# A four-stage graph network on one core: the identity products on TensorE taken out

## The chip, the cores and the metric

One NeuronCore of one Trainium2 chip runs the whole program in one launch. The metric is the device time in microseconds (us); lower is better. Three runs of the kernel before gave 1476.87, 1479.22 and 1480.15 us, median 1479.22.

## The reference, cut to what matters

625 nodes with 256 features each pass through four stages; each stage adds a graph layer and then a mixture of experts to the residual `x`, both fed by a layer norm of `x`:

```
x = x + L0_gnn(layernorm(x))   # 3 layers of dot-product attention over 20000 edges, 4 heads of 64
x = x + L0_ffn(layernorm(x))   # 8 experts, 2 per node, hidden 1024, gelu
x = x + L1_gnn(layernorm(x))   # graph attention with additive scores, 4 heads of 64
x = x + L1_ffn(layernorm(x))   # 8 experts, 2 per node, hidden 1024
x = x + L2_gnn(layernorm(x))   # graph attention with additive scores, 8 heads of 32
x = x + L2_ffn(layernorm(x))   # 2 experts for all nodes, hidden 512
x = x + L3_gnn(layernorm(x))   # 2-layer network with batch norm, then a graph convolution
x = x + L3_ffn(layernorm(x))   # 8 experts, 2 per node, hidden 682, silu gate
```

The identity products feed nothing of this: their results land in PSUM columns that later products overwrite.

## The kernel before, in words

Each engine has its own hand-written instruction stream (`block.sync`, `block.gpsimd`, `block.tensor`, `block.scalar`, `block.vector`), and semaphores tie them together. Within an engine the order is the order of the text. The 625 nodes are 5 tiles of 125 rows. All products in question are in float32, and one product with a float32 operand is two matmul instructions in the trace.

TensorE's stream goes like this. First it counts the edges into a 625 x 625 table (line 559). `turn` (L531) waits for a layer norm of VectorE and transposes it, ten transposes, and ScalarE copies the result to `XT`. Then comes L0: `l0_project` (L538 for queries and keys, L637 for values), and `attention` with `scored=True`, three times, the first two in a hardware loop with a `turn` and the next `l0_project` behind each.

`attention` runs over units, one unit being one tile and one head: 20 units in each L0 layer and in L1, 40 in L2. In step k TensorE issues `score(k)` (L587, only in L0, operands of 64 rows), `turn_probs(k-2)` (L596, five transposes) and `mix(k-3)` (L605, ten instructions). Between them VectorE adds the logarithm of the edge counts and takes the maximum (L1219, L1222), ScalarE takes the exponential (L939) and copies the transposed probabilities (L946). In L1 and L2 (`gat`) the scores are sums that VectorE and GpSimd form (L1547, L1552, L475, L487), so TensorE has only the transposes and the mix. The order of one step in TensorE's stream:

```
for k in range(units + 3):
    if scored and k < units:
        score(k)
    # identity products stood here
    if 2 <= k <= units + 1:
        turn_probs(k - 2)
    if k >= 3:
        mix(k - 3)
```

`score(k)` waits for the maximum of unit k-2, `turn_probs(k)` for the exponential of unit k and the copy of unit k-1, `mix(k)` for its copy.

`route` (L660) gives the expert logits, VectorE chooses two experts a node and lays the nodes out in blocks of 128 (L1357 to L1439; `blocks_known` is raised at L1405, just ahead of L1407), with three small products on TensorE in between (L691 to L695). `sparse_experts` then adds the bias (L706), gathers a block's nodes (L719, L724), runs the first layer (L757), the second (L771) and scatters the result (L735). L2's experts work on all nodes (L538 again, and L678), with the mean of the logits from L831. L3's graph layer is L538, L869 and L877.

The helper `keep_warm(bank, n)` (L546) issues n products of the 128 x 128 identity with itself into PSUM columns that are not in use. Its calls stand ahead of the wait in `turn` (0 to 64 products), ahead of `route` (5), ahead of the rank products (12) and the bias products (20) of `sparse_experts`, ahead of L2's experts (30), ahead of `l0_project` (4 and 20), and within `attention`: in L0 6 products in each of the steps 0, 1 and 2 and none later; in L1 and L2 16, 6 and 6 in the first three steps, and then 2 a step in L1, 1 and 2 in turn in L2.

Of the kernel before, what the change touches and what calls it, by code (L numbers as in the profile page):

```python
# [89 lines left out]
def graph_network(nc, a, out):  # L90
    with ExitStack() as ctx:
        def sb(name, shape, dt=F32):
            return ctx.enter_context(nc.sbuf_tensor(name, shape, dt))

        def sem(name):
            return ctx.enter_context(nc.semaphore(name))
# [3 lines left out]
        Z = sb("Z", [R, T, D])  # L100
# [27 lines left out]
        ident = sb("ident", [P, P])  # L128
# [83 lines left out]
        PS = ctx.enter_context(nc.psum_tensor("PS", [P, 8, 512], F32))  # L212
# [45 lines left out]
        ln_out = sem("ln_out")  # L258
# [71 lines left out]
        LN = {k: i for i, k in enumerate(["l0g", "l0f", "l1g", "l1f", "l1n", "l2g", "l2o", "l2f", "l2p", "l3g", "l3f"])}  # L330
        TURN = {k: i for i, k in enumerate(["l0_0", "l0_1", "l0_2", "l0f", "l1g", "l1f", "l2g", "l2f", "l3g", "l3f"])}
# [190 lines left out]

        @block.tensor
        def _(pe):
            def turn(src, n, wait, value, warm=0):

                keep_warm(PS[:, 0, 0:128], warm)
                pe.wait_ge(wait, value)
                for c in range(KC):
                    for t in range(T):  # L530
                        last = pe.transpose(H5[c][:, t, 0:R], src[:, t, c * 128:(c + 1) * 128], ident[0:R, 0:R])  # L531
                    last.then_inc(turned, 1)
# [6 lines left out]
                                         start=(c == 0), stop=(c == len(lhs) - 1))  # L539
                last.then_inc(done, 1)  # L540


            def keep_warm(bank, n):

                for _ in range(n):
                    pe.matmul(bank, ident[:, :], ident[:, :], start=True, stop=True)  # L546

            pe.sem_inc(onehot_free, RING)
            for g in range(GROUPS):
                for b in range(GROUP):  # L550
# [3 lines left out]
                    for t in range(T):  # L554
                        k = g * T + t
# [22 lines left out]
            def attention(ubase, tbase, heads, dh, scored):  # L578
                units = T * heads

                def score(k):
                    t, h = divmod(k, heads)
                    if k >= 2:
                        pe.wait_ge(masked, ubase + (k - 1))
                    r = slice(dh * (h % 2), dh * (h % 2) + dh)
                    for lo, w in SPLITS:
                        last = pe.matmul(H[k % 2][0:R, lo:lo + w], QT[r, h // 2, t * R:(t + 1) * R],  # L587
                                         KT[r, h // 2, lo:lo + w], start=True, stop=True)
                    last.then_inc(score_ready, 1)

                def turn_probs(k):
                    pe.wait_ge(prob, ubase + (k + 1))
                    if k >= 1:
                        pe.wait_ge(probT, ubase + k)
                    for s in range(T):
                        last = pe.transpose(G5[0:R, s, 0:R], PR[:, k % 2, s * R:(s + 1) * R], ident[0:R, 0:R])  # L596
                    last.then_inc(prob_turned, 1)

                def mix(k):
                    t, h = divmod(k, heads)  # L600
                    pe.wait_ge(probT, ubase + (k + 1))
                    if h == 0 and t >= 2:
                        pe.wait_ge(tile_out, tbase + (t - 1))
                    for s in range(T):
                        last = pe.matmul(Y[t % 2][0:R, h * dh:(h + 1) * dh], PT[:, k % 2, s, :],  # L605
                                         VS[:, s, h * dh:(h + 1) * dh], start=(s == 0), stop=(s == T - 1))
                    last.then_inc(mixed, 1)

                for k in range(units + 3):
                    if scored and k < units:  # L610
                        score(k)

                    if scored:
                        keep_warm(PS[:, 4, 256:384], 6 if k <= 2 else 0)
                    elif k <= 2:
                        keep_warm(PS[:, 0, 0:128], 16 if k == 0 else 6)
                    else:
                        keep_warm(PS[:, 0, 0:128], 2 - k % 2 if heads == 8 else 2)
                    if 2 <= k <= units + 1:
                        turn_probs(k - 2)  # L620
                    if k >= 3:
                        mix(k - 3)

            def l0_project(i):
                pe.wait_ge(xt_ready, 2 * i + 2)
                pe.wait_ge(in_graph_w, 32 * i + 32)
                for j in range(4):
                    if j >= 2:
                        pe.wait_ge(qk_done, 4 * i + (j - 1))
                    q, m = divmod(j, 2)  # L630
                    wide(H[j % 2], [GQK[:, q, c, m * 128:(m + 1) * 128] for c in range(KC)],
                         [XT[:, c, :] for c in range(KC)], P, qk_ready)
                for t in range(T):
                    if t >= 2:
                        pe.wait_ge(vs_done, T * i + (t - 1))
                    for c in range(KC):
                        last = pe.matmul(Y[t % 2][0:R, :], XT[:, c, t * R:(t + 1) * R], GVS[:, c, :],  # L637
                                         start=(c == 0), stop=(c == KC - 1))
                    last.then_inc(vs_ready, 1)
                pe.wait_ge(qk_done, 4 * i + 4)  # L640
                pe.wait_ge(vs_done, T * i + T)

            turn(Z, 0, ln_out, LN["l0g"] + 1)
            keep_warm(PS[:, 7, 0:128], 4)
            l0_project(0)
            turn_counts()
            with pe.Fori(0, LAYERS - 1) as i:
                attention(20 * i, T * i, 4, 64, True)
                turn(Z, i + 1, tile_out, T * i + T)
                keep_warm(PS[:, 4, 256:384], 20)  # L650
                l0_project(i + 1)
            attention(20 * (LAYERS - 1), T * (LAYERS - 1), 4, 64, True)

            def route(k, n):
                keep_warm(PS[:, 7, 0:128], 5)
                pe.wait_ge(xt_ready, 2 * n + 2)
                pe.wait_ge(in_small, 64)
                for t in range(T):
                    for c in range(KC):
                        last = pe.matmul(G1[0:R, t * 8:t * 8 + 8], XT[:, c, t * R:(t + 1) * R], wr[:, k, c, :],  # L660
                                         start=(c == 0), stop=(c == KC - 1))
                last.then_inc(logits, 1)
# [19 lines left out]
            def sparse_experts(name):  # L682
# [2 lines left out]
                hid = HID3 if name == "l3" else HID01  # L685
                n1 = 682 if name == "l3" else 1024

                keep_warm(PS[:, 3, 0:128], 12)
                pe.wait_ge(selected, q + 1)
                pe.wait_ge(route_consts, 11)  # L690
                pe.matmul(G0[0:R, 0:T * 8], before[:, :], SEL[:, :, :].rearrange("p t e -> p (t e)"),  # L691
                          start=True, stop=False, skip_group_check=True)
                pe.matmul(G0[0:R, 8:T * 8], ones[:, 0:R], UPTO[:, 0:T - 1, :].rearrange("p t e -> p (t e)"),
                          start=False, stop=True, skip_group_check=True)
                pe.matmul(G0[:, 64:72], ones[:, :], UPTO[:, T - 1, :], start=True, stop=True).then_inc(ranked, 1)  # L695

                if name != "l3":
# [1 line left out]
                    for t in range(T):  # L699
                        last = pe.transpose(H5[0][0:EXPERTS, t, 0:R], WD[:, t, :], ident[0:R, 0:R])  # L700
                    last.then_inc(wt_ready, 1)
                keep_warm(PS[:, 3, 0:128], 20)
                pe.wait_ge(wt_done, q + 1 if name != "l3" else 4)
                pe.wait_ge(blocks_known, q + 1)
                for t in range(T):
# [70 lines left out]

                token_blocks(pe, block_of_tokens)

            turn(Z, TURN["l0f"], ln_out, LN["l0f"] + 1, 30)
            route(0, TURN["l0f"])  # L780
            sparse_experts("l0")

            def gat(name, n, w, wload, qbase, vbase, esbase):
# [29 lines left out]
                pe.wait_ge(vs_done, vbase + T)  # L813
                pe.wait_ge(es_done, esbase + heads)
                attention(UNITS[name], TILES[name], heads, dh, False)

            turn(Z, TURN["l1g"], ln_out, LN["l1g"] + 1, 40)
            gat("l1", TURN["l1g"], GQK[:, 0, :, :], 112, 12, 15, 0)

            turn(Z, TURN["l1f"], ln_out, LN["l1f"] + 1, 24)  # L820
            route(1, TURN["l1f"])
            sparse_experts("l1")

            turn(Z, TURN["l2g"], ln_out, LN["l2g"] + 1, 40)
            gat("l2", TURN["l2g"], GQK[:, 1, :, :], 144, 14, 20, 4)

            turn(Z, TURN["l2f"], ln_out, LN["l2f"] + 1, 64)
            route(2, TURN["l2f"])
            pe.wait_ge(logits_sb, 1)
            for t in range(T):  # L830
                last = pe.matmul(G0[0:R, 0:8], mean_of[:, :], LG[:, t, :], start=(t == 0), stop=(t == T - 1))  # L831
            last.then_inc(mean_logits, 1)
            keep_warm(PS[:, 3, 0:128], 30)
            for s in range(2):
                experts(s)
            pe.wait_ge(routed, 3)
# [9 lines left out]
            for t in range(T):  # L846
                for k in range(T):
                    last = pe.matmul(G0[0:R, t:t + 1], CT[:, k, t * R:(t + 1) * R], ones[:, 0:1],
                                     start=(k == 0), stop=(k == T - 1))
            last.then_inc(deg_ready, 1)  # L850


            turn(Z, TURN["l3g"], ln_out, LN["l3g"] + 1, 30)
            pe.wait_ge(xt_ready, 2 * TURN["l3g"] + 2)
            pe.wait_ge(in_graph_w, 160)
            for m in range(KC):
# [8 lines left out]
            for t in range(T):  # L865
                if t >= 2:
                    pe.wait_ge(vs_done, 25 + t - 1)
                for c in range(KC):
                    last = pe.matmul(Y[t % 2][0:R, 0:D], QT[:, c, t * R:(t + 1) * R], GVS[:, c, 0:D],  # L869
                                     start=(c == 0), stop=(c == KC - 1))  # L870
                last.then_inc(vs_ready, 1)
            pe.wait_ge(vs_done, 25 + T)
            for t in range(T):
                if t >= 2:
                    pe.wait_ge(tile_out, 25 + t - 1)
                for s in range(T):
                    last = pe.matmul(Y[t % 2][0:R, 0:D], CT[:, s, t * R:(t + 1) * R], VS[:, s, 0:D],  # L877
                                     start=(s == 0), stop=(s == T - 1))
                last.then_inc(mixed, 1)

            turn(Z, TURN["l3f"], ln_out, LN["l3f"] + 1, 24)
            route(3, TURN["l3f"])
            sparse_experts("l3")


# [898 lines left out]
```

## Time and profile before

| | |
|---|---|
| median of three runs | 1479.22 us |
| the profiled execution | 1478.15 us |
| its span, first to last instruction | 1476.5 us |
| mean granted TensorE clock in it | 0.914 |
| TensorE matmul busy, of the span | 1391.4 us, 94% |
| VectorE / ScalarE / GpSimd busy | 692.3 / 462.1 / 152.4 us |
| chain that ended last, by engine | PE 81%, DVE 11%, issue 4%, ACT 2% |

PE is TensorE, DVE is VectorE, ACT is ScalarE, POOL is GpSimd. Times of rows are counted from the span's start. The granted clock is a share of 2.4 GHz: 1.00 is 2.4 GHz and 0.50 is 1.2 GHz, and a value between is a stretch that held both. The busy time of TensorE counts the identity products like any other.

### The profile page before, as it was taken

The numbers are of one execution on the slowest core, as the hardware profiler recorded it, in microseconds if no ns is written. First come the engines' busy times: TensorE is split into PE (matmuls) and PEld (weight loads), VectorE is DVE, ScalarE is ACT, GpSimd is POOL, SyncE is SP. The second block draws the span as 40 slices with busy tenths as digits, with TensorE's granted clock in tenths as the row PEclk, the third lists the DMA queues.
The fourth block names the chain that finished last, engine by engine and source line by source line (L and its number), as shares of the span: only waits on it lengthen the run. The fifth ranks groups of instructions, "written<-read, shape, count | busy, mean of one in ns | idle before, by whom it ended". The sixth has DMA issues, their size and how long they took to land.

```text
span 1476.5 us, 24266 instructions
## 1 busy us (share of the span) xinstructions
PE 1391.4 (94%) x9001; PEld 1243.1 (84%) x9001; DVE 692.3 (47%) x2029; ACT 462.1 (31%) x1053; POOL 152.4 (10%) x137
## 2 busy tenths in 40 slices
PE   7998999999989999988899999899999988999997
PEld 6996786777889999878799999789998767888886
DVE  8996342423443322379742322287534236443432
ACT  4555442433413222133223233165431110111111
POOL 3000000000000000067300000054310010000000
PEclk9999999999989999976989999895559989899998
DMA  3000000000036566000055664000001000545441
GB/s 95 2 1 23 7 1 28 0 0 8 1 130 214 203 204 212 9 15 1 1 200 201 203 224 143 1 1 1 1 1 58 1 15 1 212 173 185 170 175 70
DMA packets 18587, 117.74 MB, mean 80 GB/s; under 512 B 2477, under 2 KB 3457, under 8 KB 7507
## 3 DMA queue, kind: packets, MB, share of 16 engines
q1 hardware_dynamic: 17024, 110.64, 21.4%
q0 software_dynamic: 1488, 6.08, 1.5%
q8 instruction: 49, 0.80, 0.2%
q14 instruction: 26, 0.21, 0.0%
HBM read 116.08 MB, written 0.64 MB: 79 GB/s over the span
## 4 chain that ended last, share of the span: by engine, by line
PE 81%; DVE 11%; issue 4%; ACT 2%; POOL 1%; DMA 1%; SPq 0%; POOLq 0%; DVEq 0%; ACTq 0%
PE PS L757 16%; PE PS L771 11%; PE PS L605 8%; PE PS L546 8%; PE PS L559 7%; PE PS L587 5%; PE PS L596 5%; PE PS L719 5%; PE PS L735 4%; PE PS L538 4%; DVE KT L1552 3%; DVE C L1219 2%; PE PS L724 2%; PE PS L637 2%; PE PS L678 1%
## 5 line engine op out<-in xcount | busy, mean ns | idle before, releaser
L757 PEld LDWEIGHTS PS<-XB,WA 128*128 128x128 f32 (+1 forms) x1904 | 228.8, 191 | 13.9 <-issue 7.7
L757 PE MATMUL PS<-XB,WA 128*128 128x128 f32 (+1 forms) x1904 | 237.7, 284 | 2.6 <-ACT XB L1018 1.3
L546 PE MATMUL PS<-ident 128*128 128x128 f32 x1304 | 197.2, 310 | 1.7 <-ACT HT L1050 1.7
L546 PEld LDWEIGHTS PS<-ident 128*128 128x128 f32 x1304 | 181.6, 221 | 3.4 <-issue 2.4
L605 PE MATMUL PS<-VS,PT 125*125 125x64 f32 (+1 forms) x1200 | 179.8, 305 | 0.0
L605 PEld LDWEIGHTS PS<-VS,PT 125*125 125x125 f32 x1200 | 179.8, 234 | 0.0
L771 PE MATMUL PS<-WB,HT 128*128 128x256 f32 x748 | 175.1, 384 | 0.0
L771 PEld LDWEIGHTS PS<-WB,HT 128*128 128x128 f32 x748 | 136.8, 190 | 21.5 <-issue 5.6
L1033 ACT ACTIVATE HT<-PS,WA 128x128 f32<-128x128 f32 x272 | 85.3, 365 | 163.3 <-PE PS L757 163.3
L596 PE MATMUL PS<-ident,C 125*125 125x125 f32 x600 | 112.2, 328 | 18.2 <-ACT PT L946 18.0
L946 ACT ACTIVATE PT<-PS 125x625 f32<-125x625 f32 x120 | 82.5, 688 | 143.4 <-PE PS L596 143.4
L939 ACT ACTIVATE C<-C,nmx 125x625 f32<-125x625 f32 x120 | 97.1, 809 | 88.3 <-DVE nmx L1222 88.2
L559 PE MATMUL PS<-WB,WA 125*125 125x313 f16 x800 | 110.4, 301 | 9.9 <-DVE WA L1159 9.9
L559 PEld LDWEIGHTS PS<-WB,WA 125*125 125x125 f16 x800 | 108.2, 138 | 11.7 <-DVE WA L1159 10.7
L596 PEld LDWEIGHTS PS<-ident,C 125*125 125x125 f32 x600 | 94.1, 230 | 27.3 <-ACT C L939 18.2
L1219 DVE CUSTOM_DVE_ANT_0 C<-PS,LNC 125x625 f32<-125x625 f32 x60 | 48.5, 809 | 112.0 <-PE PS L587 112.0
L1492 DVE TENSOR_SCALAR SS<-iota_n,TI 128x625 fp32r<-128x625 f16 x51 | 27.9, 547 | 136.3 <-PE PS L735 136.3
L587 PE MATMUL PS<-KT,QT 64*125 64x512 f32 x240 | 80.7, 456 | 3.2 <-DVE VS L1230 2.3
L452 POOL TENSOR_TENSOR RS<-VE,half 125x5 f32<-125x5 f32 x11 | 15.2, 1385 | 627.8 <-DVE VE L1131 627.8
L587 PEld LDWEIGHTS PS<-KT,QT 64*125 64x125 f32 x240 | 39.9, 185 | 39.5 <-issue 35.4
L735 PE MATMUL PS<-YH,SS 128*125 128x256 f32 x255 | 66.9, 298 | 3.6 <-DVE YL L1450 3.6
L1552 DVE SCALAR_TENSOR_TENSOR KT<-HT,ED,XT 125x625 f32<-125x625 f32 x40 | 64.5, 1613 | 8.8 <-POOL XT L460 8.1
(277 smaller groups left out, 1704.7 us busy)
## 6 DMA issues: line engine op xcount, KB each, us to landing
WB<-in_l_w SPq DMA_DIRECT2D x34, 1024.0 KB
WA<-in_l_w SPq DMA_DIRECT2D x17, 1364.0 KB, 5.9
WA<-in_l_w SPq DMA_DIRECT2D x17, 1030.0 KB, 4.8
WA<-in_l_w SPq DMA_DIRECT2D x17, 1028.0 KB, 4.9
WB<-in_l_w SPq DMA_DIRECT2D x17, 640.0 KB
GQK<-in_l_wqk POOLq DMA_DIRECT2D x3, 512.0 KB, 3.9
GVS<-in_l_wvs POOLq DMA_DIRECT2D x3, 512.0 KB, 4.5
rows<-in_rows POOLq DMA_DIRECT2D x1, 1511.7 KB, 11.0
```

The source lines that it names most:

```text
L546: pe.matmul(bank, ident[:, :], ident[:, :], start=True, stop=True)
L559: last = pe.matmul(PS[0:R, k % 8, 0:HALF], OHD[:, b % RING, t * R:(t + 1) * R], OHS[:, b % RING, 0:HALF], start=(b == 0), stop=(b == GROUP ...
L587: last = pe.matmul(H[k % 2][0:R, lo:lo + w], QT[r, h // 2, t * R:(t + 1) * R], KT[r, h // 2, lo:lo + w], start=True, stop=True)
L596: last = pe.transpose(G5[0:R, s, 0:R], PR[:, k % 2, s * R:(s + 1) * R], ident[0:R, 0:R])
L605: last = pe.matmul(Y[t % 2][0:R, h * dh:(h + 1) * dh], PT[:, k % 2, s, :], VS[:, s, h * dh:(h + 1) * dh], start=(s == 0), stop=(s == T - 1))
L735: last = pe.matmul(OUT[t][0:R, :], SS[:, t * R:(t + 1) * R], part[:, :], start=False, stop=False, skip_group_check=True)
L757: last = pe.matmul(HB[j % 2][0:w, k * SLOTS:(k + 1) * SLOTS], WA[s][:, f * n1 + at:f * n1 + at + w], XB[:, s, f, :], start=(f == 0), stop= ...
L771: last = pe.matmul(YB[:, 0:D], HT[0:w, m, 0:SLOTS], WB[s][0:w, m * D:(m + 1) * D], start=(m == 0), stop=(m == len(hid) - 1))
L939: act.activation(PR[:, k % 2, :], SM[:, k % 2, :], ACT.Exp, bias=nmx[:, k % 2:k % 2 + 1], accum_out=den[:, t, h:h + 1]).then_inc(prob, 1)
L946: act.activation(PT[:, k % 2, :, :], G5[0:R, 0:T, 0:R], ACT.Copy).then_inc(probT, 1)
L1033: last = act.activation(HT[:, m, 0:SLOTS], HB[j % 2][:, k * SLOTS:(k + 1) * SLOTS], ACT.Gelu, bias=WA[s][:, 2048 + m:2049 + m])
L1552: v.scalar_tensor_tensor(SC[k % 2], HT[0:R, h, :], ED[:, t, h:h + 1], SLOPED[k % 2], ALU.add, ALU.max).then_inc(maxed, 1)
```

## The change

Every call of `keep_warm`, the helper and the `warm` argument of `turn` are taken out. Nothing else moves: all waits, all other products, the other four engines and all transfers are as before.

```diff
-            def turn(src, n, wait, value, warm=0):
-
-                keep_warm(PS[:, 0, 0:128], warm)
+            def turn(src, n, wait, value):
+
                 pe.wait_ge(wait, value)
...
-            def keep_warm(bank, n):
-
-                for _ in range(n):
-                    pe.matmul(bank, ident[:, :], ident[:, :], start=True, stop=True)
...
                     if scored and k < units:
                         score(k)
 
-                    if scored:
-                        keep_warm(PS[:, 4, 256:384], 6 if k <= 2 else 0)
-                    elif k <= 2:
-                        keep_warm(PS[:, 0, 0:128], 16 if k == 0 else 6)
-                    else:
-                        keep_warm(PS[:, 0, 0:128], 2 - k % 2 if heads == 8 else 2)
                     if 2 <= k <= units + 1:
                         turn_probs(k - 2)
...
             turn(Z, 0, ln_out, LN["l0g"] + 1)
-            keep_warm(PS[:, 7, 0:128], 4)
             l0_project(0)
...
                 turn(Z, i + 1, tile_out, T * i + T)
-                keep_warm(PS[:, 4, 256:384], 20)
                 l0_project(i + 1)
...
             def route(k, n):
-                keep_warm(PS[:, 7, 0:128], 5)
                 pe.wait_ge(xt_ready, 2 * n + 2)
...
-                keep_warm(PS[:, 3, 0:128], 12)
                 pe.wait_ge(selected, q + 1)
...
-                keep_warm(PS[:, 3, 0:128], 20)
                 pe.wait_ge(wt_done, q + 1 if name != "l3" else 4)
                 pe.wait_ge(blocks_known, q + 1)
...
-            turn(Z, TURN["l0f"], ln_out, LN["l0f"] + 1, 30)
+            turn(Z, TURN["l0f"], ln_out, LN["l0f"] + 1)
...
-            turn(Z, TURN["l1g"], ln_out, LN["l1g"] + 1, 40)
+            turn(Z, TURN["l1g"], ln_out, LN["l1g"] + 1)
...
-            turn(Z, TURN["l1f"], ln_out, LN["l1f"] + 1, 24)
+            turn(Z, TURN["l1f"], ln_out, LN["l1f"] + 1)
...
-            turn(Z, TURN["l2g"], ln_out, LN["l2g"] + 1, 40)
+            turn(Z, TURN["l2g"], ln_out, LN["l2g"] + 1)
...
-            turn(Z, TURN["l2f"], ln_out, LN["l2f"] + 1, 64)
+            turn(Z, TURN["l2f"], ln_out, LN["l2f"] + 1)
...
-            keep_warm(PS[:, 3, 0:128], 30)
             for s in range(2):
                 experts(s)
...
-            turn(Z, TURN["l3g"], ln_out, LN["l3g"] + 1, 30)
+            turn(Z, TURN["l3g"], ln_out, LN["l3g"] + 1)
...
-            turn(Z, TURN["l3f"], ln_out, LN["l3f"] + 1, 24)
+            turn(Z, TURN["l3f"], ln_out, LN["l3f"] + 1)
```

## Rows read from the trace of the kernel before

**Rows 1.** The page: the span, and the group of the identity products.

```profile
span 1476.5 us, 24266 instructions
...
L546 PE MATMUL PS<-ident 128*128 128x128 f32 x1304 | 197.2, 310 | 1.7 <-ACT HT L1050 1.7
```

**Rows 2.** Chain that ended last, starts of L0's layers: start us, us, what.

```profile
148.74 1.30 PE PS L587 x4
...
157.15 0.55 PE PS L596 x5
...
240.99 1.30 PE PS L587 x4
...
252.62 0.55 PE PS L596 x5
...
336.20 1.32 PE PS L587 x4
...
344.63 0.55 PE PS L596 x5
```

**Rows 3.** Timeline, 209 to 257 us: the end of the first exponential of L0's second layer.

```profile
244.24 0.19 ACT L939 ACTIVATION_READ_ACCUMULATOR C<-C,nmx 125x1 f32 x1
```

**Rows 4.** Chain that ended last, one unit of L0 in its steady run.

```profile
257.45 0.74 PE PS L596 x5
258.19 1.04 PE PS L605 x10
259.23 1.25 PE PS L587 x4
```

**Rows 5.** Stretches: PE, PEld, DVE, ACT, POOL busy (count), granted clock, DMA, GB/s.

```profile
239.50:242.70 3.20, 1.95 (x9) 1.15 (x9) 0.92 (x2) 0.00 (x0) 1.11 (x2) 1.00 0.20 61
242.90:249.60 6.70, 6.70 (x25) 5.19 (x23) 1.51 (x6) 1.82 (x4) 0.00 (x0) 0.50 0.29 117
249.80:300.00 50.20, 50.20 (x312) 38.87 (x312) 18.85 (x60) 23.77 (x48) 0.00 (x0) 1.00 0.00 0
...
643.00:721.00 78.00, 63.77 (x401) 61.48 (x400) 71.81 (x114) 29.85 (x60) 58.71 (x37) 0.76 0.00 1
968.00:1000.00 32.00, 28.00 (x240) 26.71 (x238) 29.61 (x59) 23.78 (x47) 17.45 (x13) 1.00 0.01 2
1001.00:1106.00 105.00, 105.00 (x500) 105.00 (x500) 57.12 (x121) 48.12 (x92) 31.33 (x24) 0.50 0.00 1
```

**Rows 6.** Groups by line and shape, 1001 to 1106 us: the mix products of L2.

```profile
L605 PE MATMUL PS<-VS,PT 125*125 125x32 f32 x281 | 60.6, 382 | 0.0
```

**Rows 7.** Chain that ended last: score, transpose and mix in stretches of clock 0.50.

```profile
244.61 2.40 PE PS L587 x4
...
1002.40 1.05 PE PS L596 x5
1003.45 1.95 PE PS L605 x10
```

**Rows 8.** Chain that ended last: first expert products, in the run and after a wait.

```profile
446.21 3.72 PE PS L757 x32
...
753.80 5.93 PE PS L757 x32
```

**Rows 9.** Chain that ended last: route, gather, identity and bias products.

```profile
410.13 2.10 PE PS L660 x20
...
439.23 2.40 PE PS L719 x20
...
740.49 6.49 PE PS L546 x40
746.97 2.35 PE PS L706 x10
```

**Rows 10.** Timeline of VectorE, 741 to 752 us: its first work after raising `blocks_known`.

```profile
744.23 0.17 DVE L1407 TENSOR_SCALAR BASE<-BASE 128x8 f32<-128x8 f32 x1
```

## The prediction

> **What bounds the kernel.** I read the page first, for the size of the thing: 1304 instructions, 652 identity products, occupy TensorE for 197.2 of 1476.5 us [rows 1]. That is no saving yet, since most of them run while TensorE would wait. So I followed the chain that ended last for the places where identity products stand right ahead of a real product, and then asked for the granted clock in the stretches around each wait. Two facts decide. The first is that in L0's attention TensorE is the bound: in the steady run of a layer it is busy 50.20 of 50.20 us at 2.4 GHz with VectorE at 18.85 [rows 5], and a unit costs 0.74 + 1.04 + 1.25 = 3.03 us [rows 4], with no identity product in it. The second is what a fall to 1.2 GHz does. In L2's attention the clock is 1.00 from 968 to 1000 us and 0.50 from 1001 to 1106 us, and in that last stretch TensorE is busy 105.00 of 105.00 us and the clock does not return [rows 5]. At the start of L0's second layer there is a wait (1.95 of 3.20 us busy), then 6.7 us at 0.50 in which TensorE is busy without a break, and then 1.00 for the rest [rows 5]; what ran in those 6.7 us, besides two scores, was 24 instructions of the identity. The first and third layer's start held 2.4 GHz, also with 36 identity instructions among the first three scores.
>
> **The change part by part.** The sum is made against the profiled execution, 1478.15 us (span 1476.5 and 1.65 around it), which lies 1.07 below the median of the runs shown, 1479.22.
>
> (a) *Starts of L0's layers.* From the first score to the first transpose it takes 157.15 - 148.74 = 8.41, 252.62 - 240.99 = 11.63 and 344.63 - 336.20 = 8.43 us [rows 2]. Without identity products three scores of 1.25 follow one another, 3.7 us, and the first exponential is out 244.43 - 240.99 = 3.4 us after the first score [rows 3], so nothing else is late. Gain 4.7 + 7.9 + 4.7 = 17.3 us, if the clock holds.
>
> (b) *L2's attention.* 281 mix instructions, ten a unit, are 28 of the 40 units in 105 us, 3.75 each [rows 5, 6]. A unit's own work at 1.2 GHz is 1.05 + 1.95 = 3.00 [rows 7]; gain 28 x 0.75 = 21. The other 12 units ran in 33 us, 2.75 each, bounded by VectorE (29.61 of 32) at 2.4 GHz [rows 5]; with less on TensorE I take them at 1.2 GHz too: +3, and +1.5 to fill the pipeline. Net gain 16.5. The bounds: at 2.4 GHz throughout VectorE's 2.75 would rule, a gain of 28; if VectorE's and ScalarE's waits take over, 0. I take the value between, as TensorE was the bound in the stretch that counts.
>
> (c) *Work after a wait begins at 1.2 GHz.* The same 32 expert products take 3.72 in the run and 5.93 where they follow a wait [rows 8]: 2.2 us for a dense burst to get back to speed. Six bursts that began at 2.4 GHz would join these (two `l0_project`, the projections of L1 and L2, L2's experts, L3's first product): +13.2, with 0 and twice that as bounds. The expert loops behind L0, L1 and L3 pay it already.
>
> (d) *Short products on the way at 1.2 GHz.* Ten transposes of `turn` cost about 0.8 more (twice 1.05 against 0.74, and what no longer hides behind ScalarE's copy) in six stages: +4.8. Twenty route products of 2.10 [rows 9] grow by the ratio of the mix, 1.95 to 1.04 [rows 4, 7], by 1.85, in four stages: +7.4. L2's mean of the logits is half a route: +1.0.
>
> (e) *Identity products that end late.* In L1's experts they end at 746.97, and VectorE had raised `blocks_known` by 744.23: 2.7 late [rows 9, 10]; in L3's alike. There the bias (2.35) and gather (2.40) products at half speed cost some 2.3 and 2.0 more, net +1.6 twice, +3.2. At five other places I bound the delay by 0 and these 2.7 and take 5.6 in all: -5.6.
>
> (f) *L1's attention.* VectorE is busy 71.81 of 78 us [rows 5] over 20 units, 3.9 us a unit, and TensorE's 3.00 at 1.2 GHz stays under it, so its identity products cost nothing, and neither does losing them; if VectorE were faster than 3.00 a unit, TensorE would show. Only the drain grows: two transposes and three mixes, 2 x 0.31 + 3 x 0.91 = 3.3, less eight identity instructions of 0.15: +2.2. The 128 ahead of L2's `turn` and those ahead of the ranks lie under VectorE's norm and routing: 0.
>
> Sum: -17.3 - 16.5 + 13.2 + 13.2 + 3.2 - 5.6 + 2.2 = -7.6, that is 1470.6, **if L0's layers keep their clock**.
>
> (g) *If one does not.* The wait between `l0_project` and the first score stays, and the identity products that followed it go. If the clock falls there, the layer runs on its own products, and nothing in the rows brings 2.4 GHz back with such products alone: L2's transposes and mixes, the same two lines of code, stayed at 0.50 for 105 us [rows 5]. A unit then costs 2.40 + 1.05 + 1.95 = 5.40 [rows 7] in place of 3.03: 20 x 2.37 = 47.4, and three scores at 2.40 in place of 3.7 us take back 3.5 of (a). One layer: +50.9. Its bounds are 2.2 (a quick return as in (c)) and 51; I take the long one because the nearest row is L2's. The next `l0_project` is a dense burst and begins the next layer at 2.4 GHz, so each layer is a draw of its own.
>
> By the Trainium skill, "TensorE: Matmul & The Clock Gate", section "Part 1: The HAM clock gate", the throttled state is the default and sustained activity releases it. Taken at its word a busy TensorE would come back within any layer, and the sum would be some 1473 where one layer falls; the 105 busy microseconds at 0.50 [rows 5] do not agree.
>
> **The rivals.** How often does a start fall? Of three starts in the trace one did [rows 5], and it did with identity products close behind. I take one in three each: none 0.30, one 0.44, two 0.22, three 0.04.
>
> *None falls* (0.30): 1470.6, some 1472 against the median. This is the other side: the 43 or so us of waste in L2's attention and at L0's starts go, and only cold bursts are paid. It decides at one point, the granted clock in the first 10 us behind each `l0_project`. For it: two of three starts held, and three scores in a row leave no wait after the first. Against: the second fell. Its own range, from the bounds of (b), (c) and (e), is 1456 to 1490.
>
> *A layer falls and comes back* (0.07, taken from the falling cases): 1473 to 1476. For it only 242.9 to 249.6 [rows 5], where identity products ran; the skill's sentence above is this case.
>
> *Two or three fall* (0.19 and 0.04): 1470.6 + 101.8 = 1572 and 1623. The rows that give one give these.
>
> *The forecast, one falls* (0.40): 1470.6 + 50.9 = 1521.5, and 1.07 more for the median: **1522.5**.
>
> **How the numbers follow.** A measurement of this kernel can tell some 0.2%, 3 us. Faster by more than that: four fifths of "none" and a little of "comes back", 0.25. Within it: 0.06. Slower: the rest, 0.69. The range goes from 1460, the lower part of "none", to 1578, two falls with some spread; three falls and the low tail of "none" stay out. One fall alone would be 1503 to 1537, by (b) and (c).
>
> **What would show it.** In the new trace: no L546; in each L0 layer the granted clock either 1.00 or 0.50 from its first scores to its last mix, and units of 3.03 or 5.40 us; L2's attention at 0.50 throughout with units of 3.00, some 16 us shorter; `turn` and `route` at twice their time and the first dense burst behind each wait some 2 us longer; L1's attention unchanged but for its drain. I am wrong if the three layers keep 1.00 (then the time is near 1472), if a layer at 0.50 returns by itself, or if L2's attention is held by something other than TensorE.

## The result, and the profile after

Four runs of the changed kernel gave 1528.51, 1529.76, 1628.15 and 1825.42 us; four of the kernel before, on the same chip, gave 1476.87 to 1483.79, median 1479.68. The ratio is 1.033 [1.029, 1.037]: slower. It leaves out the two longest runs, which are over 1.5% above the fastest, and what sets them apart is a question of the experiments. The forecast was 1522.5, and the profiled execution took 1528.51.

The page of the changed kernel: span, busy time, and the granted clock in 40 slices. Behind it stands the same row of clocks of the kernel before.

```profile
span 1526.9 us, 21658 instructions
...
PE 1338.3 (88%) x7697; PEld 1170.5 (77%) x7697; DVE 692.4 (45%) x2029; ACT 463.2 (30%) x1053; POOL 151.9 (10%) x137
...
PEclk9999555998977999965559999855555958799998
```

```profile
PEclk9999999999989999976989999895559989899998
```

The identity products are gone (9001 matmuls less 1304 are 7697) and the other engines do what they did. TensorE is busy 1338.3 us, where 1391.4 less the 197.2 of [rows 1] would leave 1194: the instructions that are left take 144 us more. Before, the digit 5 stood in one place, L2's attention. Now it stands in four: L0's first layer (from 153 us), L1's attention (from 687 us), L2's attention (from 992 us, longer than before) and one slice at 1222 us, just ahead of L3's graph layer. The same stretches by window, with the columns of [rows 5]: the three layers of L0, L1's attention, L2's attention.

```profile
153.00:262.00 109.00, 107.61 (x373) 84.26 (x373) 22.95 (x75) 28.36 (x58) 0.00 (x0) 0.50 0.00 1
293.00:350.00 57.00, 56.33 (x366) 44.79 (x365) 22.24 (x73) 28.49 (x58) 0.00 (x0) 1.00 0.00 0
382.00:436.00 54.00, 54.00 (x347) 42.60 (x346) 24.91 (x78) 28.01 (x57) 0.00 (x0) 1.00 0.00 1
...
686.00:764.00 78.00, 64.89 (x291) 62.09 (x291) 70.44 (x113) 28.94 (x58) 56.91 (x36) 0.50 0.00 1
1011.00:1145.00 134.00, 126.08 (x599) 125.85 (x600) 92.78 (x184) 76.21 (x143) 53.70 (x40) 0.50 0.00 1
```

L0's first layer needs 109 us for 373 instructions, at half the clock at which the second runs 366 in 57 us. L1's attention has gone from 0.76 in [rows 5] to 0.50 and loses nothing in its units: VectorE, busy 70.44 of 78 us and 71.81 before, sets their pace. Where L0's first layer fell is in the timeline of TensorE (start us, us, line, shape, and the idle time before it with what ended it). L581 is L587 of before, L590 is L596, L599 is L605.

```profile
148.77 1.34 PE L581 MATMUL PS<-KT,QT 64*125 64x512 f32 x8 [0.96 <-ACT CT L967]
151.13 1.33 PE L581 MATMUL PS<-KT,QT 64*125 64x512 f32 x4 [1.02 <-DVE mx L1201]
152.38 0.81 PE L590 MATMUL PS<-ident,C 125*125 125x125 f32 x5
153.12 2.47 PE L581 MATMUL PS<-KT,QT 64*125 64x512 f32 x4
...
158.86 2.46 PE L581 MATMUL PS<-KT,QT 64*125 64x512 f32 x4
161.25 1.41 PE L590 MATMUL PS<-ident,C 125*125 125x125 f32 x5
162.46 2.20 PE L599 MATMUL PS<-VS,PT 125*125 125x64 f32 x10
164.59 2.07 PE L581 MATMUL PS<-KT,QT 64*125 64x512 f32 x2
```

Three things are to be seen. The first two scores, eight instructions, are done in 1.34 us, as long as four took before. Behind them TensorE waits 1.02 us, since the third score needs the maximum of the first. Two short pieces later the same score takes 2.47 in place of 1.25, and from there a unit costs 164.59 - 158.86 = 5.73 us, to the end of the layer. By the starts that is 2.39 for the score, 1.21 for the transposes and 2.13 for the mix; the durations in this view overlap at their ends and add up to more. Layer 3 runs as in [rows 4]; this is the chain that ended last, start, us, what:

```profile
393.54 1.04 PE PS L599 x10
394.58 1.26 PE PS L581 x4
395.84 0.74 PE PS L590 x5
```

In L2 the same chain holds nothing but transposes and mixes, and TensorE has no gap:

```profile
1023.63 1.21 PE PS L590 x5
1024.84 1.95 PE PS L599 x10
```

A unit is 1.21 + 1.95 = 3.16 us. The pieces behind waits, again from that chain: `l0_project`, route (L645), `turn` (L530), L1's projection (L776), bias (L689), gather (L702) and the first dense burst (L740), answering to [rows 8, 9].

```profile
267.76 11.28 PE PS L537 x32
...
447.59 4.38 PE PS L645 x20
...
654.24 2.36 PE PS L530 x10
...
657.37 6.72 PE PS L776 x20
...
790.65 4.59 PE PS L689 x10
795.24 4.46 PE PS L702 x20
801.66 5.54 PE PS L740 x32
```

Route went from 2.10 to 4.38, the bias from 2.35 to 4.59, the gather from 2.40 to 4.46. The table sets the start of the same product in both traces side by side, so that each line gives what one stretch cost or gained, up to the start of the next:

```
stretch                                                      us, after less before
counting, first turn, first project                                   0.0
first score to first transpose, L0 layers 1 / 2 / 3     -4.6 / -7.9 / -4.6
L0 layer 1, behind its first transposes                             +50.0
L0 layers 2 and 3, behind theirs                                      0
l0_project 2 and 3, keys and queries                         +2.6, +1.7
late identity products, ahead of four turns                  -5.7 in all
seven turns, with what hangs on them                  +0.9 to +1.1 each
routes (L0, L1, L2, L3)                           +2.1, +1.3, +2.1, +2.1
first projections of L1 and L2                               +2.1, +2.4
first product of L3, in two bursts                           +2.2, +1.4
L1 attention: first steps, drain                             -1.1, +2.8
L0, L1 and L3 experts, start                           +0.8, +1.6, +1.8
L1 experts, behind their start                                       -0.4
L2's mean of the logits; L2 experts' first products           +1.1, +0.7
L2 attention, from its projection to its first mix                   -1.2
L2 attention, from its first mix to the next turn                    -9.8
end of the program                                                  +50.4
```

### The profile page after: what moved, and what is told of

Same layout as the page of the kernel before. It is cut to its first block, busy times and chain, and to the rows that moved or that the text cites. A ratio compares the mean times of both kernels' runs of the same rounds, so it can differ in the third digit from the quotient of the medians.

```text
span 1526.9 us, 21658 instructions
## 1 busy us (share of the span) xinstructions
PE 1338.3 (88%) x7697; PEld 1170.5 (77%) x7697; DVE 692.4 (45%) x2029; ACT 463.2 (30%) x1053; POOL 151.9 (10%) x137
## 4 chain that ended last, share of the span: by engine, by line
PE 69%; issue 16%; DVE 10%; ACT 2%; POOL 2%; DMA 0%; POOLq 0%; SPq 0%; DVEq 0%; ACTq 0%
PE PS L740 15%; PE PS L754 11%; PE PS L599 7%; PE PS L553 7%; PE PS L702 5%; PE PS L537 4%; PE PS L590 4%; PE PS L718 4%; DVE KT L1534 2%; PE PS L707 2%; PE PS L581 2%; PE PS L625 1%; PE PS L645 1%; PE PS L663 1%; PE PS L530 1%
## 5 line engine op out<-in xcount | busy, mean ns | idle before, releaser
L740 PE MATMUL PS<-XB,WA 128*128 128x128 f32 (+1 forms) x1904 | 237.2, 283 | 2.6 <-ACT XB L1000 1.3
L740 PEld LDWEIGHTS PS<-XB,WA 128*128 128x128 f32 (+1 forms) x1904 | 228.2, 190 | 13.9 <-issue 7.7
L599 PEld LDWEIGHTS PS<-VS,PT 125*125 125x125 f32 x1200 | 224.1, 284 | 0.0
L599 PE MATMUL PS<-VS,PT 125*125 125x64 f32 (+1 forms) x1200 | 221.8, 352 | 0.0
L590 PE MATMUL PS<-ident,C 125*125 125x125 f32 x600 | 143.0, 392 | 29.2 <-ACT C L921 15.2
L590 PEld LDWEIGHTS PS<-ident,C 125*125 125x125 f32 x600 | 116.2, 279 | 40.1 <-issue 26.9
L581 PE MATMUL PS<-KT,QT 64*125 64x512 f32 (+1 forms) x240 | 95.0, 541 | 6.3 <-DVE mx L1201 3.1
L581 PEld LDWEIGHTS PS<-KT,QT 64*125 64x125 f32 x240 | 46.1, 221 | 50.2 <-issue 42.3
L530 PE MATMUL PS<-ident,Z 125*128 125x125 f32 x100 | 22.0, 401 | 58.9 <-DVE Z L1118 54.7
L1010 ACT ACTIVATE SG<-PS 128x128 f32<-128x128 f32 x102 | 28.3, 278 | 125.3 <-PE PS L740 125.3
```

The lines of the kernel that those rows point to most:

```text
L740: last = pe.matmul(HB[j % 2][0:w, k * SLOTS:(k + 1) * SLOTS], WA[s][:, f * n1 + at:f * n1 + at + w], XB[:, s, f, :], start=(f == 0), stop= ...
```

## The experiments

The runs of the kernel before that stand beside them had medians of 1479.94 us (for the first three experiments), 1480.66 (for the one on the attention's identity products alone and for the last) and 1477.57 (for the other four).

**The changed kernel again, nothing edited.** How often does it fall?

> The changed kernel once more, for the spread of its runs. Theory (each L0 layer either keeps 2.4 GHz or runs at 1.2 GHz to its last mix): times stand in steps of 50 us, near 1478 (no layer at 1.2 GHz), 1528 (one), 1578 (two) and 1628 (three), and in the profile each layer has units of 3.0 us at a granted clock of 1.00 or of 5.4 to 5.7 us at 0.50, with no layer that changes between its tenth unit and its last. Rival (a start at 1.2 GHz costs a few us and TensorE recovers by itself): the runs agree with each other within 1% and no layer holds 0.50 beyond its first 10 us.

Measured, 13 runs: seven from 1477.08 to 1480.09, five from 1528.38 to 1530.91, one of 1633.16. Nothing lies between. The mean granted clock of a whole run makes the same steps: 0.836 to 0.839 in the seven, 0.806 to 0.807 in the five, 0.752 in the last (and 0.754 and 0.641 in the 1628.15 and the 1825.42 us runs of the result). The profiled run is one of the five, with its fall in layer 1, as in the result; this is its window, and layers 2 and 3 stand at 1.00.

```profile
153.00:262.00 109.00, 107.61 (x372) 83.67 (x372) 24.05 (x77) 29.73 (x60) 0.00 (x0) 0.51 0.00 1
```

So the time has steps of 50 us: seven of seventeen runs without a fall, seven with one, none near 1578, where two would put it, two near 1630, where three would, and the one of 1825.42. The seven lowest stand at 0.999 [0.996, 1.002] of the kernel before: without a fall the change is worth nothing.

**Only the identity products at the starts of L0's layers put back.**

> The changed kernel with the 6 identity products in each of steps 0, 1 and 2 of L0's three layers put back, and no others. Theory: no layer falls for good, the 50 us go, the gain at the starts (4.6 + 7.9 + 4.6 us) goes too: 1528.5 - 50 + 17 = 1495, and all runs within 1%. Rival (the loss lies in the six bursts and in the short products outside L0's attention): 1528 or more, as those are not touched.

```diff
                     if scored and k < units:
                         score(k)
 
+                    if scored and k <= 2:
+                        keep_warm(PS[:, 4, 256:384], 6)
```

Five runs, 1494.59 to 1495.46: 1.010 [1.006, 1.013]. No run lost the 50 us, where ten of seventeen lost 50 or more without these 36 instructions a layer. The clock still fell in the profiled run, at the start of layer 1, right behind the first score, but it came back among the identity products (L545 identity, L586 score):

```profile
150.16 2.93 PE L545 MATMUL PS<-ident 128*128 128x128 f32 x12
153.02 1.57 PE L586 MATMUL PS<-KT,QT 64*125 64x512 f32 x4
```

```profile
150.20:153.40 3.20, 3.20 (x14) 2.98 (x14) 0.97 (x3) 0.91 (x2) 0.00 (x0) 0.50 0.00 0
153.60:218.00 64.40, 63.00 (x410) 50.15 (x408) 24.39 (x78) 29.02 (x58) 0.00 (x0) 1.00 0.00 1
```

So these products do not keep every start at 2.4 GHz; they bring it back, as in the second layer of the kernel before [rows 5]. Against the 1479.0 of the changed kernel without a fall they cost 16 us; (a) had 17.3.

**The changed kernel with each of the first scores made to wait.** The second and third score may go only when VectorE has the maximum of the one before. The third had to wait for the first maximum already, so this is one gap more, and the first two scores no longer run together.

> The changed kernel with scores 1 and 2 of each L0 layer made to wait for the maximum of the score before, so that TensorE waits twice more at each layer's start. Theory (the waits at the start decide, and the layer's own products do not bring 2.4 GHz back): all three layers at 0.50 from start to end in nearly every run, 1628 us, give or take 6 for the waits themselves. Rival (a fall is chance that the start has no part in): the same spread as the changed kernel, 1528 to 1628, and two more us a layer.

```diff
-                    if k >= 2:
+                    if k in (1, 2):
+                        pe.wait_ge(masked, ubase + k)
+                    elif k >= 2:
                         pe.wait_ge(masked, ubase + (k - 1))
```

Four runs, 1640.74 to 1646.94, median 1641.14: 1.110 [1.105, 1.115], and all three layers fall in the profile. Its timeline at the first start, TensorE (L583 is the score), and its first two layers by window:

```profile
148.73 1.30 PE L583 MATMUL PS<-KT,QT 64*125 64x512 f32 x4 [0.99 <-ACT CT L969]
151.09 1.33 PE L583 MATMUL PS<-KT,QT 64*125 64x512 f32 x4 [1.06 <-DVE mx L1203]
153.49 2.46 PE L583 MATMUL PS<-KT,QT 64*125 64x512 f32 x4 [1.07 <-DVE mx L1203]
```

```profile
153.50:263.10 109.60, 109.60 (x372) 84.98 (x372) 22.01 (x71) 29.03 (x58) 0.00 (x0) 0.50 0.00 1
296.00:415.00 119.00, 112.29 (x385) 87.04 (x383) 26.75 (x87) 30.11 (x61) 0.71 (x1) 0.50 0.00 2
```

With one more gap of a microsecond all three layers fell in the profile, and in all four runs by their times. In the first layer TensorE is then busy for 109.60 of 109.60 us, to the end of its last mix, and the clock stays at 0.50. The time is 13 us above the 1628 expected: from the first score to the last mix layer 1 takes 114.4 us here and 110.3 in the result's trace, 4.1 for the wait and the lost overlap where 2 had been allowed.

**The same, and one burst of identity products in the middle of a layer.** Does the low clock hold itself, or does something else hold it?

> e4 (forced falls) with 24 identity products in one run ahead of score 8 of each L0 layer. Theory (two states that each hold themselves): the clock comes back to 1.00 within the 24 products, some 8 us, and stays for the layer's last 12 units, 2.7 us less each: 1641 - 3 x (12 x 2.7 - 8) = 1568 us. Rival (the products of the attention themselves pull the clock down to 0.50): it falls again soon after the burst, and the time is e4's plus 3 x 8, some 1665 us.

```diff
+                    if k == 8:
+                        keep_warm(PS[:, 0, 0:128], 24)
```

1554.23 and 1556.29, ratio 1.051. Timeline of TensorE around the burst (L545), and windows of the first layer ahead of and behind it:

```profile
182.33 1.41 PE L599 MATMUL PS<-ident,C 125*125 125x125 f32 x5
183.54 2.20 PE L608 MATMUL PS<-VS,PT 125*125 125x64 f32 x10
185.54 7.79 PE L545 MATMUL PS<-ident 128*128 128x128 f32 x48
193.26 1.32 PE L590 MATMUL PS<-KT,QT 64*125 64x512 f32 x4
```

```profile
153.00:178.00 25.00, 24.73 (x77) 17.94 (x77) 5.22 (x18) 6.85 (x14) 0.00 (x0) 0.50 0.00 0
191.00:236.00 45.00, 43.61 (x293) 35.41 (x293) 16.15 (x52) 19.21 (x38) 0.00 (x0) 1.00 0.00 1
```

Behind the burst a score takes 1.32 again and the clock stays at 1.00 to the layer's end. The three bursts bring back 1641.1 - 1555.3 = 86 us, 28.6 each, where 73 had been expected. So behind its start the attention of L0 holds either level by itself, and here it took other products to bring it up.

**The kernel before without the identity products of L2's steady run.** Step (b) alone.

> The kernel before with only the identity products of L2's attention from step 3 on taken out (60 products, 120 instructions). Theory (L2's attention sits at 1.2 GHz with or without them, and there they are work on the path): 10 us faster than before, 1469, L2's units 3.15 us throughout at 0.50. Rival (they hold 2.4 GHz for part of the stage and that is worth more): 0 to 10 us slower than before.

```diff
-                        keep_warm(PS[:, 0, 0:128], 2 - k % 2 if heads == 8 else 2)
+                        keep_warm(PS[:, 0, 0:128], 0 if heads == 8 else 2)
```

Nine runs, median 1469.4: 0.994 [0.991, 0.997], a gain of 8.2 by the medians. L2's attention by window, and two pieces of its chain (L596 the transposes, L605 the mix):

```profile
978.00:1094.00 116.00, 116.00 (x555) 116.00 (x554) 79.79 (x163) 65.58 (x125) 43.93 (x33) 0.50 0.00 1
```

```profile
1041.36 1.94 PE PS L605 x10
1043.30 1.21 PE PS L596 x5
```

116 of 116 us at 0.50, 3.15 a unit: TensorE is the bound, as in the changed kernel, and the transposes take 1.21. The rival was right in its first half: this stage fell at 978 us, where the kernel before held 1.00 until 1000 [rows 5]. What the products gave there was less than what they cost later.

**The kernel before without the attention's identity products alone.** What are the others worth?

> The changed kernel with all identity products outside the attention put back (in turn, ahead of l0_project, route, ranks, bias and L2's experts), so that only those of the attention are out. Theory: what the change costs outside the attention is 25 us (by the shift between the two traces, 26 by the prediction's terms (c) to (f)), so runs without a fall stand at 1478 - 25 = 1453 and runs with one fall at 1503. Rival (outside the attention they cover waits only and cost or give nothing): 1478 and 1528.

```diff
-                    if scored:
-                        keep_warm(PS[:, 4, 256:384], 6 if k <= 2 else 0)
-                    elif k <= 2:
-                        keep_warm(PS[:, 0, 0:128], 16 if k == 0 else 6)
-                    else:
-                        keep_warm(PS[:, 0, 0:128], 2 - k % 2 if heads == 8 else 2)
```

1505.20, 1508.61, 1509.37 and 1610.80: 1.019 [1.014, 1.024] by the three. None of the four is at 1453, and in the profiled run it is layer 3 that has the fall, not layer 1 (windows of layers 1 and 3; the second begins 6 us ahead of the fall):

```profile
153.00:206.00 53.00, 53.00 (x338) 41.70 (x337) 21.50 (x70) 27.50 (x57) 0.00 (x0) 1.00 0.01 1
...
322.00:388.00 66.00, 63.96 (x216) 47.49 (x216) 17.74 (x53) 18.15 (x37) 0.59 (x1) 0.55 0.02 5
```

With one fall this kernel is at 1508.61 (the middle of three) and the changed one at 1528.76 (of seven), so the identity products outside the attention are worth some 20 us; 25 were expected. Without a fall it would be at some 1509 - 50 = 1459, an estimate that no run shows.

**The kernel before with L0's identity products moved into the waits.** The 18 ahead of the first transposes go; five stand ahead of the last wait in `l0_project`, four ahead of the last wait of `turn_counts` (the layer's transposed counts), four ahead of the third score, which waits for the first maximum.

> The kernel before with L0's 18 identity products between the first scores moved into the two waits: 5 ahead of the last wait of l0_project (4 ahead of that of the count transposes) and 4 ahead of score 2. Theory (the fall is decided by those waits, so products in them protect the clock as well and lie on no path): no fall in any run, and the 4.6 + 7.9 + 4.6 us of the starts are gained: 1479.5 - 17 = 1462. Rival (the products must stand among the scores): falls in some runs, 1510 or 1560.

```diff
+                keep_warm(PS[:, 7, 256:384], 4)
...
+                    if scored and k == 2:
+                        keep_warm(PS[:, 4, 256:384], 4)
                     if scored and k < units:
                         score(k)
...
-                        keep_warm(PS[:, 4, 256:384], 6 if k <= 2 else 0)
+                        pass
...
+                keep_warm(PS[:, 7, 256:384], 5)
```

Four runs, 1460.05 to 1465.16, median 1462.76: 0.988 [0.984, 0.991], no fall. The chain at the second start (L546 identity, L588 score, L597 transposes):

```profile
235.50 1.11 PE PS L546 x10
236.61 0.14 issue
236.75 1.34 PE PS L588 x8
238.09 1.09 PE PS L546 x8
239.18 1.26 PE PS L588 x4
240.44 0.74 PE PS L597 x5
```

From the first score to the first transpose are 240.44 - 236.75 = 3.69 us, where it was 11.63 [rows 2], and both gaps of a microsecond are filled. The gain is 14.8 us by the medians, where 17 was expected.

**The kernel before with more identity products in L2.** Two in every step, and from step 14 on twelve in every eighth: the opposite of the change, so that L2's attention stays at 2.4 GHz.

> The kernel before with 2 identity products in every step of L2's attention (was 1 and 2 in turn) and 12 more in steps 14, 22, 30 and 38, where TensorE waits for VectorE to finish a tile. Theory (one wait at the first finished tile drops the clock, and the stage's own products do not bring it back): the clock stays at 1.00 and VectorE's 2.75 us a unit is the bound: 110 us for the stage in place of 136, 1479.5 - 26 = 1453. Rival (it falls all the same): units of some 4 us at 0.50 and 48 products more, 1490 to 1500.

```diff
-                        keep_warm(PS[:, 0, 0:128], 2 - k % 2 if heads == 8 else 2)
+                        keep_warm(PS[:, 0, 0:128], 2)
+                        if heads == 8 and k >= 14 and k % 8 == 6:
+                            keep_warm(PS[:, 0, 0:128], 12)
```

Four runs, median 1444.71: 0.977 [0.973, 0.980], 33 us less by the medians, more than the 26 expected.

```profile
960.00:1074.00 114.00, 110.97 (x947) 107.90 (x948) 99.00 (x197) 75.67 (x143) 54.49 (x41) 0.98 0.01 1
```

VectorE, 99.00 of 114, is now nearly the bound there; in the stretch at 0.50 of [rows 5] it was busy 57.12 of 105.

**The last two together, the late ends trimmed** (`turn`: l0f 30 to 27, l1g and l2g 40 to 34, l3g 30 to 19; the bias 20 to 18) **and more ahead of the ranks** (12 to 22, 26 and 28 in L0, L1 and L3).

> The kernel before with the edits of e6 and e7 together, and fewer identity products where they ended after the wait (turn of L0's experts 27, of L1 and L2 34, of L3 19, bias 18), more where they ended before it (ranks 22, 26, 28). Theory: the gains add, 1478.5 - 16.5 - 34 = 1428, and 5 to 9 us more for the late ends: 1420. Rival (a wait elsewhere takes the gain back): 1440 or more.

```profile
span 1422.2 us, 24478 instructions
...
PEclk9999999999989999986789999979999899999998
```

Six runs, 1419.33 to 1423.86, median 1421.37: 0.960 [0.957, 0.962]. With 1410 more matmul instructions than the changed kernel (9107 against 7697) it is the fastest of all, 4% below the kernel before. The two edits had gained 14.8 and 32.9 us alone; the other 12 of the 59.3 came with the trimmed and the added products, which no run separates.

## Why the prediction was right and wrong

**What a fall does was forecast rightly.** One layer fell at its start, stayed at 1.2 GHz to its end and was released by the burst of the next `l0_project`; that is step (g) as it stands in the result's trace, 50.0 us for 50.9. That the two agree so well is luck, as two errors cancel. The unit in it is 5.73 rather than 5.40, since transposes and mix take 1.21 and 2.13 there and not 1.05 and 1.95: 6.6 us more over 20 units. On the other side, (g) added 3.5 for three scores at 2.40 which are among its twenty already, and in the run these three scores and the first transposes still ran at 2.4 GHz, which saves another 4. No run shows the rival "falls and comes back", which had 0.07: the layer with a fall stayed low over 107.61 busy of 109 us (the rest is a wait behind its last mix), and over 109.60 of 109.60 with the wait added. The Trainium skill's "TensorE: Matmul & The Clock Gate", section "Part 1: The HAM clock gate", which has sustained activity release the throttle, would bring these layers back if taken at its word; the trace does not agree: here it took the identity products of the burst experiment, and being busy was not enough.

**What led to a fall was only in part as (g) had it.** It named the wait between `l0_project` and the first score, and expected "three scores in a row leave no wait after the first". They don't stand in a row: the first two run together, in 1.34 us, and then 1.02 us pass until the first maximum is there. The description of the kernel has that wait, and (g) passed over it. The first three scores still ran at 2.4 GHz, and the clock fell 2 us behind that second gap. The wait that (g) named can do it too: in the second layer of the kernel before, and in layer 1 with the identity products at the starts put back, the clock fell right behind the first score, with no second gap, and came back. That the gaps matter is shown from both sides: one more gap, and every layer of the profiled run falls; identity products in both gaps, and none of four runs does. With the second gap filled and the first left, as in those two cases, falls still begin and come back; no run fills the first alone, so the share of each stays open. The gain of (a) came out as 4.6 + 7.9 + 4.6 = 17.1 for 17.3 all the same, as the gap fills what the overlap saves.

**Step (b) is the term that failed**, and it decides what "none falls" means: -9.8 from its first mix on, -11.0 from its projection on, for -16.5. The unit was put at 1.05 + 1.95 = 3.00, with the transposes of [rows 7], a row in which they stand right behind identity products. In an uninterrupted run they take 1.21, and 40 x 0.15 = 6.0 us, about all that is missing, are there by the prediction's own sum; that TensorE is the bound was right. The experiment on (b) alone gives 8.2. So without a fall the kernel takes 1479.0, not 1472, level with the kernel before where the forecast had it 7.6 faster. The 0.25 for "faster" rested on that case; with (b) at its measured size it would have been "same". The 6 us that the forecast's 1522.5 lacks to 1528.5 are in the main the same.

**The small terms held.** (c) had 2.2 for each of six cold bursts; they cost 0.7 to 3.6, and 13.1 together for 13.2. (d) had 1.85 for a route, which cost 2.1 three times and 1.3 once, 0.8 for a turn in six places, which cost 0.9 to 1.1 in seven, and 1.0 for the mean, 1.1 measured. (e) had -5.6 at the late ends, -5.7 measured, and +1.6 each in the expert starts of L1 and L3, +1.6 and +1.8. (f) had 2.2 for L1's drain, 2.8 measured, and nothing for its units, and its window keeps VectorE at 70.44 of 78. The experiment on the attention alone puts (c) to (e) together at 20 for 24.

**The chances.** One fall was given 0.44 and came in 7 of 17; none 0.30 and 7 of 17; two 0.22 and 0 of 17; three 0.04 and 2 of 17. That the four runs of the result held none without a fall is luck: seven of the thirteen later ones had none, and with these the same kernel comes out level with the kernel before, a case that had 0.06. The layers do not look like the separate draws that "each layer is a draw of its own" made of them, though so few runs do not prove it: by their times the two runs near 1630 have all three falls, and none has two. The kernel without the attention's identity products alone fits that: 1505 to 1509 three times, and 1610.80, 102.2 above their middle, as for two more.

**What stays open.** What settles, in one run, whether a start falls: the same code fell in layer 1 twice and, with identity products elsewhere, in layer 3, and no trace of the changed kernel shows three falls. And the run of 1825.42: three falls account for 1630, its mean clock of 0.641 says that more of the program was at 1.2 GHz than L0, and without a trace it can't be said where.

## What to carry to other kernels

Products that do nothing paid here where they stood inside a wait and ended before it did. Between real products they are work like any other, and pay only if the clock that they hold gives back more, as those added in L2 did. Ahead of taking them out, look for stages that hold whichever clock they begin with, and for the gap at their start: there one microsecond can decide over fifty, and the time of the kernel comes in steps. When several runs differ by a whole multiple of one figure, look for that stage before you take a median, and take a duration from a row whose neighbours are those that it will have after the change.

## What the hardware showed beyond that

- Two scores whose operands have 64 rows, the first head's in rows 0 to 63 and the second's in rows 64 to 127, ran at once: eight instructions in 1.34 us with no wait between them, against 1.30 and 1.33 for four each where a wait stands between. By the Trainium skill, "TensorE: Matmul & The Clock Gate", section "Part 3: Packing small matmuls — row/col tiling", products on different groups of rows of the array overlap; the times agree.
- At 1.2 GHz, from start to start, the ten instructions of L0's mix took 2.13 us and L2's, with half the columns, 1.97; five transposes took 1.21 in L0 and 1.18 in L2, and 1.05 behind identity products [rows 7].
- In L2 a granted clock of 0.98 over the stage, in place of 0.50 over most of it, was worth 33 us, although it took more instructions on the engine that was the bound.
